# Gated graph network on one core: one piece of preparation per VectorE step, the first state's sum on GpSimd, results spread over steps

**Profile.** The page is one execution under the profiler, slowest core; times in us unless marked ns, Lnnn a source line. Parts: engine busy times, 40 slices in busy tenths (PEclk is TensorE's granted clock), DMA queues, the critical chain, the costliest instruction groups (busy, mean ns, idle before and its releaser), DMA issues.

```text
span 413.6 us, 6634 instructions
## 1 busy us (share of the span) xinstructions
PE 392.9 (95%) x2125; PEld 209.2 (51%) x2125; DVE 344.2 (83%) x656; ACT 305.3 (74%) x490; POOL 251.7 (61%) x228
## 2 busy tenths in 40 slices
PE   4779999899999999999999999999999999999993
PEld 3335555455545555555545555555554555555552
DVE  5999888788899888888899888788899867776677
ACT  4766878587866877887867797878777777677662
POOL 2645656465678655575678666665568754445544
PEclk9999999999999999999999999999999999999998
DMA  7743555464644665554535555456435433322243
GB/s 217 196 92 53 135 83 138 65 141 80 140 88 105 157 94 131 78 128 78 140 63 120 122 120 123 105 134 95 102 77 104 101 53 68 61 51 53 51 53 101
DMA packets 125135, 42.35 MB, mean 102 GB/s; under 512 B 99046, under 2 KB 125100, under 8 KB 125100
## 3 DMA queue, kind: packets, MB, share of 16 engines
q1 hardware_dynamic: 123680, 41.24, 48.1%
q10 hardware_dynamic: 1420, 0.69, 0.6%
HBM read 13.34 MB, written 4.19 MB: 42 GB/s over the span
## 4 chain that ended last, share of the span: by engine, by line
PE 59%; issue 12%; POOL 10%; DVE 10%; DMA 4%; ACT 4%; DVEq 0%; POOLq 0%; ACTq 0%
PE p_agg L385 11%; PE p_z L412 5%; PE p_z L411 5%; PE p_z L410 5%; PE p_r L410 5%; PE p_r L412 5%; PE p_r L411 5%; POOL zh L853 5%; POOL hT L845 4%; DMA hT<-hN 3%; PE p_hn L412 3%; PE p_hn L410 3%; PE p_hn L411 3%; PE p_in L412 2%; PE p_in L411 2%
## 5 line engine op out<-in xcount | busy, mean ns | idle before, releaser
L845 POOL TENSOR_TENSOR hT<-h,hT 128x512 f16<-128x512 f32 x77 | 89.1, 1157 | 105.7 <-ACT hT L540 105.7
L853 POOL TENSOR_TENSOR zh<-z,h 128x512 f32<-128x512 f32 (+1 forms) x81 | 108.3, 1336 | 3.0 <-ACT z L492 1.9
L385 PE MATMUL p_agg<-A,hN 128*128 128x256 f16 x640 | 82.9, 273 | 0.2 <-POOL hN L813 0.2
L385 PEld LDWEIGHTS p_agg<-A,hN 128*128 128x128 f16 x640 | 62.5, 98 | 24.9 <-POOL hN L813 0.7
L533 ACT ACTIVATE agg<-p_agg 128x512 f16<-128x512 f32 x80 | 47.7, 596 | 32.3 <-PE p_agg L385 31.9
L715 DVE TENSOR_TENSOR ru<-ru,p_in 128x512 f32<-128x512 f32 (+1 forms) x81 | 54.6, 675 | 14.2 <-PE p_in L412 14.0
L546 ACT ACTIVATE z<-p_z,bias_z,scales 128x512 f32<-128x512 f32 x79 | 60.9, 770 | 6.0 <-PE p_z L412 6.0
L540 ACT ACTIVATE hT<-h 128x512 f16<-128x512 f32 x77 | 48.3, 627 | 19.4 <-DVE h L706 17.6
L527 ACT ACTIVATE ru<-p_r,bias_r,scales 128x512 f32<-128x512 f32 x80 | 60.8, 760 | 0.2 <-PE p_r L412 0.2
L781 DVE SCALAR_TENSOR_TENSOR ru<-p_hn,bias_hn,ru 128x512 f32<-128x512 f32 x80 | 59.2, 740 | 0.5 <-ACT ru L527 0.5
L674 DVE TENSOR_TENSOR agg<-p_agg,agg 128x512 f16<-128x512 f32 x80 | 54.3, 678 | 0.0
(11 more groups left out here) (136 smaller groups left out, 767.5 us busy)
## 6 DMA issues: line engine op xcount, KB each, us to landing
adj_in<-in_adj SPq DMA_DIRECT2D x16, 512.0 KB, 4.1
xs<-in_x SPq DMA_DIRECT2D x14, 256.0 KB, 4.3
out<-adj_in SPq DMA_DIRECT2D x14, 256.0 KB, 2.5
hN<-hT SPq DMA_TRANSPOSE x77, 3.1
xs<-in_x SPq DMA_DIRECT2D x1, 512.0 KB, 3.8
h<-in_L_gnn_weight SPq DMA_DIRECT2D x1, 320.0 KB, 5.1
hT<-hN SPq DMA_TRANSPOSE x16, 3.1
out<-adj_in ACTq DMA_DIRECT2D x1, 256.0 KB, 2.4
```

What stands on the lines that cost most here:

```text
L385: t = nc.tensor.matmul(p_agg[w][:, b * N:(b + 1) * N], hN[:, pair, part, 2 * b + hf, :], A[:, pair, 2 * b + hf, :], start=(m == 0), stop=( ...
L845: nc.gpsimd.tensor_tensor(hT[:, pair, 1, :], h[:, pair, :], hT[:, pair, 0, :], ALU.subtract).then_inc(s_lo, 1)
L853: nc.gpsimd.tensor_tensor(zh[k % 2][:, cols], z[k % 2][:, cols], h[:, slot(k), cols], ALU.mult).then_inc(s_zh, 1)
```

**Old kernel.**

- time, median of 3 runs (lowest, highest): 417.29 us (417.1, 417.9)
- time of the profiled execution: 415.39 us
- its span: 413.6 us
- PE busy: 392.9 us (95%)
- DVE busy: 344.2 us (83%)
- ACT busy: 305.3 us (74%)
- POOL busy: 251.7 us (61%)
- `y` sum on DVE (L625): 12 times, mean 680 ns
- `y` mask on DVE (L633): 12 times, mean 789 ns
- first state's sum on DVE (L690): 16 times, mean 883 ns
- adjacency tile on DVE (L682): 16 times, mean 1461 ns
- low part of `hT` on POOL (L845): 77 times, mean 1157 ns
- `zh` on POOL (L853): 81 times, mean 1336 ns
- `rstd` on POOL (L819): 16 times, mean 1041 ns

**Computes.**

```python
h = jnp.maximum(_layernorm(x, axis=-1), 0.0)       # x: 32 x 256 x 128
A = (adj != 0).astype(x.dtype)                     # 32 x 256 x 256
for l in range(5):
    m = jnp.einsum('bnd,de->bne', h, weight[l])
    agg = jnp.einsum('bij,bid->bjd', A, m)
    h = gru_cell(agg, h, w_ih, w_hh, b_ih, b_hh)
    # r = sigmoid(i_r + h_r); z = sigmoid(i_z + h_z); n = tanh(i_n + r * h_n); h' = (1 - z) * n + z * h
out = x + h * mask[..., None]
```

**Modification.** Pieces of the next group's preparation move to other steps (`prepared(k, stage, later)`: `later` is the step offset from step 4 on), the first state's sum goes to GpSimd from step 4 on, and sums, masks, residuals and stores of a group's four results are placed by two lists of steps within a group.

```diff
+SUM_AT = (19, 21, 23, 31)
+MASK_AT = (20, 22, 27, 35)
...
+        def ending(k, at):
+
+            return next((o for o in range(LAST_SPLIT) if end(o) and k == GSTEPS * group(o) + at[o % GP]), None)
...
 # SyncE, first_parts: transpose of the first state
-                if p := prepared(k, 2):
+                if p := prepared(k, 2, 3):
...
-                if end(k - 3) and split(k - 3) and k - 3 != LAST_SPLIT:
-                    o, w = k - 3, (k - 3) % 2
-                    e = end_count(o)
-                    wait(sp, s_y, e + 1)
+                if (o := ending(k - 1, MASK_AT)) is not None:
+                    w = o % 2
+                    wait(sp, s_y, end_count(o) + 1)
...
 # ScalarE, first_state(k, part) and the high part of hN
-                if p := prepared(k, 0 if part == 0 and k >= GP else 1):
+                if p := prepared(k, 1, 1 + part):
...
-                if p := prepared(k, 2):
+                if p := prepared(k, 2, 3):
...
 # VectorE, result_parts and masked
-                if end(k - 3) and k - 3 < LAST_SPLIT:
-                    o, w = k - 3, (k - 3) % 2
+                if (o := ending(k, SUM_AT)) is not None:      # masked: MASK_AT
+                    w = o % 2
...
 # VectorE, moments_of
-                if p := prepared(k, 0):
+                if p := prepared(k, 0, 1):
...
 # VectorE, adjacency_tile
-                if p := prepared(k, 1 if k < GP else 2):
+                if p := prepared(k, 1, 2):
...
 # VectorE, step
                 result_parts(k)
+                masked(k)
                 direct_result(k)
                 if k >= GP:
+                    moments_of(k)
                     adjacency_tile(k)
-                    first_sum(k)
                 if real(k - 1):
                     minus_n(k, *cuts(k - 1)[0])
-                if k >= 0:
-                    moments_of(k)
-                masked(k)
...
 # GpSimd, step
+                if k >= GP and (p := prepared(k, 3, 5)):
+                    q, _ = p
+                    wait(pool, s_ht0, 16 * (q + 1))
+                    nc.gpsimd.tensor_tensor(h[:, q, :], hT[:, q, 0, :], hT[:, q, 1, :], ALU.add).then_inc(s_h0, 1)
-                if p := prepared(k, 2):
+                if p := prepared(k, 2, 3):
...
-                if p := prepared(k, 0):
+                if p := prepared(k, 0, 1):
...
-                if end(k - 3) and split(k - 3) and k - 3 != LAST_SPLIT:
-                    residual(k - 3)
+                if (o := ending(k - 1, MASK_AT)) is not None:
+                    residual(o)
```

More of the change, by code:

```diff
@@ L627, in masked @@
             def masked(k):
-                if end(k - 3) and k - 3 < LAST_SPLIT:
-                    o, w = k - 3, (k - 3) % 2
+                if (o := ending(k, MASK_AT)) is not None:
+                    w = o % 2
                     wait(dve, s_ysum, end_count(o) + 1)
```

**Forecast.** TensorE was taken as the limit where the change acts, with only its stalls to win: 417.3 - 3.6 (stalls) + 0.3 (sum meeting other work) = 414.0 us, put down as 413.9, range 412.6 to 415.9.

**After the run.** New time over old: 0.985, so faster.

| | before | after |
|---|---|---|
| time, median (lowest, highest) | 417.44 us (417.1, 417.9), 4 runs | 411.0 us (410.85, 411.56), 4 runs |
| ratio after / before | | 0.985, 95% interval 0.9831 to 0.987 |
| time of the profiled execution | 415.39 us | 411.06 us |
| its span | 413.6 us | 409.3 us |

The change makes the kernel 6.4 us faster; 413.9 us was predicted, in a range that began at 412.6. Between the two profiled executions the win is 4.3 us, so two questions are open: where the 4.3 us went, and what the other 2 us are.

The account below looks back on a forecast made before the run.

Parts of the forecast that it names:

- The wait for the transpose makes one stall, and it goes: VectorE stood 2.83 us in `first_sum` for the first state's transpose; TensorE's resulting 1.49 us stall for `agg` should vanish.
- Each of three group ends loses about 0.71 us, and that goes: At three group ends TensorE is busy 4.09 of 4.80 us; the loss of about 0.71 us each should vanish.
- The first failing step: The predicted gain from both kinds of TensorE stall vanishing: 1.49 + 3 x 0.71 = 3.6 us.
- The sum goes into a hole of GpSimd: The added GpSimd sum, estimated 1.2 to 1.8 us, fits the 2.04 us hole ahead of the low part of hT.
- the allowance of 0.3 us: Steps 21, 41 and 61: 0.1 us each, as the sum meets a residual and a VectorE sum wanting the same memory.
- the prediction's rival: GpSimd becomes late, `zh` holds up `h`: 4.8 us added against 3.6 won, 418.5 us; slower was given 0.06.
- 417.3 less the traced gain: Whole-kernel time: 417.3 us less 3.6 us of traced stalls plus 0.3 us, giving 414.0 us.
- the second failing step: Taking the 3.6 us of traced stalls off 417.3 us in the forecast sum.
- The other VectorE work only changes place: VectorE work besides the moved sum and the stalls was said only to change place; no gain or cost was counted.

**Why the prediction was right in kind and wrong in size.**

**The main cause.** The kernel is faster because VectorE no longer stands waiting for the first state's transpose and no longer has the crowded steps at the group ends that made TensorE wait for `agg`. Every step of TensorE from the fifth to the last but one now takes 4.76 us: in the profiled execution of before four steps were too long by 1.66, 0.89, 0.88 and 0.88 us, 4.3 us in all, and the span fell by 4.3 us. Over half of the win comes from the first state's sum: with that alone put two steps later and on GpSimd, the kernel took 413.5 us against 416.9 us; two steps later but still on VectorE, 415.1 us. The rest came with the new places of results and preparation together. Whether the results' new places would do with the old preparation once the sum is on GpSimd was not tried.

**"The wait for the transpose makes one stall, and it goes": right.** VectorE waited 2.83 us for the transpose, everything behind it was late, and TensorE's step was 1.66 us too long. With the sum left on VectorE and only moved two steps later, that long step vanished, though the total fell by just 1.8 us, since the sum then fell among a result's sum and mask. With the sum in its old place, but of data already there, the long step vanished as well.

**"Each of three group ends loses about 0.71 us, and that goes": right, but mis-sized.** The first failing step is the sum of the stalls, 1.49 + 3 x 0.71 = 3.6 us. It was read from TensorE's idle time, and a matmul's row is modelled 0.38 us long while the next starts after 0.21 us, so a part of every stall lies under a row. From the starts of the steps the four stalls are 1.66 + 0.89 + 0.88 + 0.88 = 4.3 us. The Trainium skill says on its page "Perfetto Trace Analysis", section "Identifying the Most-Contended Engine", that the busy share of matmuls is no good measure of how close a kernel is to roofline, because pipelined instructions look smaller in the trace. The rows here agree that the busy figure misleads, though here a row is longer than the distance to the next one: 0.7 us of four stalls lay under such rows.

**"The sum goes into a hole of GpSimd": right; the allowance of 0.3 us for it was not needed.** The sum took 1.15 to 1.16 us in all twelve places and waited for nothing. GpSimd did become late at times, as the prediction's rival had it, where a residual and `zh` follow the sum: VectorE waited for `zh` 19 times, 6.2 us in all, 0.62 us at the longest. No step of TensorE became longer. (The sum 417.3 - 3.6 + 0.3 gives 414.0; that 413.9 was put down decides nothing.)

**"417.3 less the traced gain": the second failing step.** The rows came from an execution of 415.39 us, 1.9 us below the median, and their stalls were taken off the median as if it had no others. An execution of the same kernel that took 418.12 us had 1.16 us more of long steps at the group ends: one result's sum had slipped from 0.08 us ahead of GpSimd's `zh` to 0.11 us behind it and took 1.71 us in place of 0.68, and another had waited 0.74 us for a store and took 1.08 us. The changed kernel has no long steps there in either of its two traces, so this part of the win was missing from the forecast. Another 1.16 us of that execution were a fall of the granted clock to 0.57 at 30 to 34 us, which the changed kernel has in some executions too (0.58, and 412.5 us in place of 411.2), so it is no merit of the change. The medians differ by 6.4 us in the first comparison (417.44 against 411.0 us) and by 4.0 us in a later one (416.49 against 412.52), where three of the four runs of the changed kernel had the lower mean clock. Leaving out the executions with a low mean clock narrows it: of the kernel before 44 later executions have a clock of 0.994 or more, with a median of 416.55 us (415.22 to 417.48), and of the changed kernel five in the two comparisons, from 410.85 to 411.56 us, median 411.06. So by estimate the change is worth about 5.5 us at such a clock. 4.3 us of them are the traced long steps; the other 1.2 us would fit the varying group ends, but only one trace of that kernel shows those. Why the kernel before took 0.9 us more in the first comparison, 417.44 us, is open.

**"The other VectorE work only changes place": wrong as a judgement of its worth.** Two of the three parts of the change were worth nothing, or less, without the other. The results' new places alone made the kernel slower, 417.9 against 416.9 us, because the residual then met the old, late `rstd` on GpSimd and VectorE waited up to 0.94 us for `zh`. The new preparation with the sum on GpSimd but the results in their old places took 414.9 us, 1.4 us more than the sum on GpSimd alone; in its trace the last result's sum and mask of each group end began behind operations of GpSimd (1.09 to 1.53 and 1.15 us in place of 0.68), and one sum waited 0.37 us for a store. With both, 411.0 to 412.5 us.

**VectorE's busy time rose while the kernel got faster.** The masks take 1148 ns on average against 789 and `var_s` 544 against 187: eight of the twelve masks took 1.06 or 1.57 us, and all twelve `var_s` of the later groups 0.64 to 0.69 us, each begun while GpSimd was at `hT` or `zh`. All of it falls into steps that have room, as none of TensorE's steps is long. The lines of the changed kernel:

```profile
L638 DVE TENSOR_TENSOR adj_in<-adj_in,mask_t 128x512 f32<-128x512 f32 x12 | 13.8, 1148 | 0.0
...
L669 DVE TENSOR_SCALAR var_s<-moments 128x4 f32<-128x4 f32 x16 | 8.7, 544 | 0.6
```

**What to carry to other kernels.**

Where one engine sets the pace, list its step lengths from start to start: the few long steps are what moving work to other places can win, and the idle column shows less than their excess. Before subtracting a traced stall from a median time, see whether the traced execution is a typical one. Moving work into holes pays only when the work already there has been moved out of the way on every engine concerned; try the parts of such a change singly before taking one of them over, and count the buffers when a store moves a step.

**What the runs showed of the hardware.**

- **VectorE's sum and GpSimd's `zh` stop each other, and the order of starting decides who pays.** A 128x512 sum of two SBUF tensors on VectorE took 0.68 us when it began 0.09 us ahead of GpSimd's `zh`, which then took 1.72 us in place of 1.27; begun 0.11 us behind, it took 1.71 us and `zh` 1.27. The Trainium skill, "SBUF — State Buffer", section "SBUF: two separate sides", calls the shared port pair an exclusive lock held for the whole instruction by whichever starts first. The sum that began second agrees with it: it ended at 132.23 us, 0.55 us after `zh` had ended at 131.68. A shift of 0.2 us in a start went with a step longer by 0.66 us.
- **The granted clock fell early in some executions and not in others of the same kernel.** In four of the eleven traces, of four different kernels, it was 0.57 to 0.61 (mean between the levels of 1.2 and 2.4 GHz) from 30 to 34 us, after TensorE had been busy 7.3 to 7.6 of 10 us and stood 1.48 us; the first steps took about 1.2 us longer. Traces that kept 1.00 had the same stall of 1.48 us ahead.
- **Two result buffers are just enough at one result a step.** With the store a step later than before, six waits for it made 25.1 us, up to 4.8 us each.
